# A fused two-layer transformer block on eight cores: residual turned ahead of its normalise, centred gate weights, and the second half's chain re-ordered

## The chip, the cores and the metric

One Trainium2 chip, 8 cores, one program on each. Time is device time in microseconds of the slowest core, the median of the runs. The cores do not talk to each other: each computes one batch entry with the tokens of one half first.

## What is computed

```
x = layernorm(x + L0_attn(x))     # 512 tokens x 256, 16 heads of 128, 4 key-value heads, elu+1 linear attention, then Wo
x = layernorm(x + L0_ffn(x))      # gate over 8 experts, the best one picked by token, rank-8 update
x = layernorm(x + L1_attn(x))     # 16 heads of 16, softmax over 256 keys
x = layernorm(x + L1_ffn(x))      # top 2 of 8 experts, with low-rank terms
...
L0_ffn:
  x_diff = x - select_mean_diff;  x_diff /= norm(x_diff)
  score = ((select_weight . x_diff) ** 2).sum(-1)
  gate = sigmoid(imp_slope * (score - imp_center))
  scale, idx = gate.max(), gate.argmax()
  out = (1 - scale) * x + scale * (bias[idx] + lora_degen[idx] . (lora_update[idx] . (x - debias[idx])))
```

The input is (4, 512, 256) in fp32, and the second layer reads it as four batches of 256 tokens with the two halves of the features rearranged, so that a core ends with 256 tokens' worth of output.

## The kernel before

A core handles 512 tokens in two halves (X = 0, 1) of two tiles of 128 each. TensorE (`pe`), ScalarE (`act`), VectorE (`dve`), GpSimd (`pool`) and SyncE (`sp`) each run a fixed list of steps; a step waits on counting semaphores, and each engine works strictly in the order written. fp32 products are made of three fp32r passes over a high and a low part: the high part is a copy by ScalarE, the low part a subtraction by VectorE or GpSimd. There are eight PSUM banks of 128 x 512; `last_read` remembers for each bank which semaphore frees it, and `take(i)` waits for it.

Stages in order of time: keys, values and the state of layer 0; queries; then the head loop `for i in range(32)`, in which `project(i)` adds head i (16 of half 0, then 16 of half 1) into `bank_y[X]`, `factor(i + 5)` spreads the inverse denominators, and `scaled_hi`, `scaled_lo` split the scaled queries. When the heads of a half are done, that half goes through a chain of small steps:

residual, statistics, `rstd` (GpSimd), `normalize(1)`, `turn_x1` (four transposes), `x1T_out`, `select` (the gate products with `fw`), `projections`, `squares`, `gate_scores`, `gate_exp`, `gate_pick`, `turn_hm`, `hmT_out`, `update`, `add_update`, statistics, `rstd`, `normalize(2)`, `turn_x2`, `x2T_out`, `x2T_rest`, `query_key`, `qk_out`, `qk_rest`, `place_quad`, `placed_out`.

The chain of half 0 is spread over steps 15 to 27 of the head loop, that of half 1 over what comes behind it. `query_key(0)` and `(1)` are the two parts of half 0, `query_key(2)` that of half 1; `value(X)` makes the values.

Then the attention loop of layer 1, `for u in range(51)`: step u makes the scores of the u-th pair of half and head (`score(u)`, 32 of them), VectorE takes their maxima (`maximum(u)`), and every fourth step these are turned and shifted into the queries by ScalarE (`shift_out`) and two small DMAs on SyncE's queue. 11 steps later (`LAG`) the turned scores are made, ScalarE takes the exponential, and every four steps `context`, `turn_context` and `context_out` gather a group of four heads. `GROUP_TURNS` is the order of the eight groups. `keep_busy(n, home)` issues n matmuls of 512 columns whose result nobody reads; `BUSY_AT` says at which steps and into which bank. Behind it come the output projection and the experts, `out_project`, `add_attention`, `turn_x3`, `expert_*`.

In the changed places the names are: `LO_BY_POOL` (which low parts GpSimd makes: all those of half 1), `X2_HOMES, QK_HOMES, V_HOMES` (banks), `constant_sums` (L552, sums over D of products of the gate weights with the mean differences), `fconst` (their copy, taken off in `projections`), `place_home`.

## Time and profile before

| | us |
|---|---|
| median of 3 runs | 187.75 (187.59 to 188.74) |
| the profiled execution | 187.4 |
| its span on the slowest core, core 1 | 185.6 |
| spans of cores 0 to 7 | 182.1, 185.6, 185.5, 182.6, 182.0, 182.4, 185.6, 183.5 |
| mean granted clock of cores 0 to 7 | 0.981, 0.972, 0.972, 0.976, 0.985, 0.981, 0.968, 0.967 |
| busy on core 1: TensorE, VectorE, ScalarE, GpSimd | 162.4, 121.7, 100.7, 49.0 |

The profile is one execution. All windows and timelines below are in microseconds from the start of the span, of core 1 unless another is named. A granted clock of 1.00 is 2.4 GHz, 0.50 is 1.2 GHz; a value between the two is a mean over a stretch with both.

### The profile page before, as it was taken

What the parts mean: (1) busy time and instruction counts of PE and PEld (TensorE: products, weight loads), DVE (VectorE), ACT (ScalarE), POOL (GpSimd) and SP (SyncE); (2) the same over time, 40 slices, a digit from 0 to 9 for tenths busy, and PEclk for the clock granted to TensorE, in tenths of its full rate; (3) what the DMA queues carried; (4) which work ended last, traced back from release to release, by engine and by line L of the source; (5) the groups of instructions that cost most, each with busy time, mean ns of one, the idle gap of its engine ahead of it and who ended that gap; (6) DMA issues with size and microseconds to landing.
All of it is one profiled execution on the core that took longest, in us unless ns stands there. A gap on an engine that the chain in (4) does not pass through costs nothing.

```text
span 185.6 us, 3440 instructions; the slowest of 8 cores (182.0 to 185.6 us)
## 1 busy us (share of the span) xinstructions
PE 162.4 (88%) x1183; PEld 129.7 (70%) x1183; DVE 121.7 (66%) x310; ACT 100.7 (54%) x246; POOL 49.0 (26%) x57
## 2 busy tenths in 40 slices
PE   7839998999998999997894886998899899899981
PEld 5627888997886889886793775765675555557860
DVE  0046995775688758669385556868557999346772
ACT  2044645787785876664545116453278877872220
POOL 2000966699301321256535110022000000010111
PEclk9975999999999999999799999999999999999999
DMA  6889985280000000000000000000000000000001
GB/s 178 232 280 213 282 283 174 106 348 7 0 0 0 4 0 0 4 0 0 2 5 0 0 0 0 4 0 4 0 5 2 2 5 7 2 4 0 0 4 57
DMA packets 5717, 10.26 MB, mean 55 GB/s; under 512 B 1852, under 2 KB 3268, under 8 KB 5572
## 3 DMA queue, kind: packets, MB, share of 16 engines
q1 hardware_dynamic: 5412, 8.99, 15.5%
q10 hardware_dynamic: 288, 1.05, 2.1%
q8 instruction: 10, 0.16, 0.3%
q14 instruction: 7, 0.06, 0.1%
HBM read 9.71 MB, written 0.26 MB: 54 GB/s over the span
## 4 chain that ended last, share of the span: by engine, by line
PE 63%; DVE 16%; issue 7%; ACT 5%; DMA 5%; POOL 1%; SPq 0%; POOLq 0%; DVEq 0%; ACTq 0%
PE bank L482 12%; PE bank L543 7%; DMA xT<-in_xT 5%; PE bank L675 4%; PE bank L513 4%; DVE nmax L1398 4%; PE bank L713 3%; PE bank L448 3%; PE bank L729 3%; PE bank L454 2%; PE bank L451 2%; PE bank L778 2%; PE bank L498 2%; PE bank L465 2%; PE bank L700 2%
## 5 line engine op out<-in xcount | busy, mean ns | idle before, releaser
L1398 DVE TENSOR_REDUCE nmax<-bank 128x2 f32<-128x512 f32 x32 | 21.7, 688 | 5.0 <-PE bank L675 4.6
L383 POOL TENSOR_TENSOR ln_rstd<-ln_mv,half 128x2 f32<-128x2 f32 (+1 forms) x8 | 5.0, 625 | 74.3 <-DVE ln_mv L1321 74.3
L1053 ACT ACTIVATE probs<-bank 128x512 f32<-128x512 f32 x32 | 18.3, 595 | 3.2 <-PE bank L700 2.8
L950 ACT ACTIVATE eq<-bank,bq_neg 128x256 f32<-128x256 f32 x32 | 15.1, 473 | 8.6 <-PE bank L482 7.9
L482 PE MATMUL bank<-xT_hi,wq_lo 128*128 128x256 f32 x64 | 19.5, 304 | 0.0
L1260 DVE SCALAR_TENSOR_TENSOR sq<-bank,bq,eq 128x256 f32<-128x256 f32 x32 | 15.2, 480 | 5.1 <-ACT eq L954 5.1
L482 PE MATMUL bank<-xT_lo,wq_hi 128*128 128x256 f32 x64 | 17.8, 278 | 0.0
L482 PE MATMUL bank<-xT_hi,wq_hi 128*128 128x256 f32 x64 | 17.8, 278 | 0.0
L1284 DVE TENSOR_TENSOR sq<-sq,bank 128x256 f32<-128x256 f32 x32 | 12.6, 408 | 7.8 <-PE bank L527 7.8
L675 PE MATMUL bank<-ks,qs 48*128 48x256 f32 x64 | 14.3, 321 | 2.2 <-DVE nmax L1398 1.3
L675 PEld LDWEIGHTS bank<-ks,qs 48*128 48x128 f32 x64 | 8.9, 185 | 9.2 <-issue 6.7
L365 POOL TENSOR_TENSOR wq_lo<-sq,wq_hi 128x1024 fp32r<-128x1024 f32 x4 | 9.9, 2484 | 20.0 <-ACT wq_hi L966 19.9
L371 POOL TENSOR_TENSOR s_lo<-sq,s_hi 128x256 fp32r<-128x256 f32 x12 | 8.8, 738 | 24.0 <-ACT s_hi L993 23.9
L543 PE MATMUL bank<-m_hi,s_late 128*128 128x256 f32 x64 | 14.4, 298 | 0.0
L700 PE MATMUL bank<-qs,ks 64*128 64x256 f32 x64 | 13.4, 323 | 0.3 <-ACT probs L1053 0.3
L954 ACT ACTIVATE eq<-eq 128x256 f32<-128x256 f32 x32 | 12.8, 407 | 0.1
L482 PEld LDWEIGHTS bank<-xT_hi,wq_lo 128*128 128x128 f32 x64 | 12.0, 188 | 1.0 <-issue 0.4
L482 PEld LDWEIGHTS bank<-xT_lo,wq_hi 128*128 128x128 f32 x64 | 12.0, 188 | 0.2
L482 PEld LDWEIGHTS bank<-xT_hi,wq_hi 128*128 128x128 f32 x64 | 12.0, 188 | 0.0
L371 POOL TENSOR_TENSOR s_late<-sq,s_late 128x256 fp32r<-128x256 f32 x12 | 8.8, 740 | 11.6 <-ACT s_late L993 11.6
L543 PEld LDWEIGHTS bank<-m_hi,s_late 128*128 128x128 f32 x64 | 11.2, 197 | 0.8 <-issue 0.8
L993 ACT ACTIVATE s_hi<-sq 128x256 fp32r<-128x256 f32 x16 | 6.6, 414 | 7.2 <-DVE sq L1284 7.2
(231 smaller groups left out, 438.9 us busy)
## 6 DMA issues: line engine op xcount, KB each, us to landing
sq<-in_wqT SPq DMA_DIRECT2D x4, 512.0 KB, 11.0
wo<-in_woT SPq DMA_DIRECT2D x1, 2048.0 KB, 16.7
raw<-in_wqkv SPq DMA_DIRECT2D x1, 768.0 KB, 5.4
raw<-in_win SPq DMA_DIRECT2D x1, 648.0 KB, 6.7
sq<-in_wkT ACTq DMA_DIRECT2D x1, 512.0 KB, 3.6
xT<-in_xT SPq DMA_DIRECT2D x2, 256.0 KB, 8.7
sq<-in_wvT ACTq DMA_DIRECT2D x1, 512.0 KB, 9.5
x<-in_x SPq DMA_DIRECT2D x1, 512.0 KB, 7.9
```

Of the source, the lines that this page charges most:

```text
L365: pool.tensor_tensor(wq_lo[:, :, chunk_q(c)], raw_q[:, :, chunk_q(c)], wq_hi[:, :, chunk_q(c)].bitcast(F32), ALU.subtract).then_inc(wq_lo_ ...
L371: pool.tensor_tensor(lo_slot(i), sq[:, n, half_tokens(X)], hi_slot(i).bitcast(F32), ALU.subtract).then_inc(s_lo_ready[1], 1)
L482: mm = pe.matmul(bank[home][:, 0:TH], lhs, rhs, start=m == 0, stop=m == 3 * KD - 1)
L543: mm = pe.matmul(bank_y[X][:, t * D:(t + 1) * D], lhs, rhs, start=n == 0 and m == 0 and t == 0, stop=n == H0 - 1 and m == 2, skip_group_ch ...
L675: return pe.matmul(bank_s[u % 2][:, t * TH:(t + 1) * TH], qs[rows_of(par, ROWS_S), slot, t * P:(t + 1) * P], ks[rows_of(par, ROWS_S), slot ...
L700: return pe.matmul(bank_st[u % 2][:, t * TH:(t + 1) * TH], ks[rows_of(par, ROW_TILE), slot, key], qs[rows_of(par, ROW_TILE), slot, :], sta ...
L950: act.activation(eq[:, i % EXP_RING, :], bank[query_home(i)][:, 0:TH], ACT.Relu, bias=bq_neg[:, h:h + 1], scale=-1.0).then_inc(eq_capped, 1)
L954: act.activation(eq[:, i % EXP_RING, :], eq[:, i % EXP_RING, :], ACT.Exp, scale=-1.0).then_inc(eq_ready, 1)
L1053: act.activation(probs[:, u % PROBS, :], bank_st[u % 2][:, :], ACT.Exp, scale=SCALE1).then_inc(p_ready, 1)
L1260: dve.scalar_tensor_tensor(out=sq[:, n, half_tokens(X)], in0=bank[query_home(i)][:, 0:TH], scalar=bq1[:, h:h + 1], in1=eq[:, i % EXP_RING, ...
L1284: dve.tensor_tensor(sq[:, n, half_tokens(X)], sq[:, n, half_tokens(X)], bank[factor_home(i)][:, 0:TH], ALU.mult).then_inc(scaled, 1)
L1398: dve.tensor_reduce(nmax[:, u // 4, :, u % 4], bank_s[u % 2][:, :].rearrange("p (t n) -> p t n", t=TPH), AX.X, ALU.max, negate=True).then_ ...
```

## The change

It has these parts.

1. `turn_x1` turns the residual sum `x`, not the normalised `xf`, and waits for `res_ready`. The mean is taken out of the gate weights: `constant_sums` makes the sum of each column of `fw` over D as well, and VectorE subtracts a 256th of it from `fw`. `projections` multiplies by the inverse deviation and subtracts `fconst`, one instruction per 128 tokens.
2. `update` goes into one bank per 128 tokens and signals each; `add_update`, merge, `rstd` and `normalize(2)` of half 0 run by 128 tokens, and `turn_x2` of half 0 is in two parts.
3. The steps of half 0's chain are moved forward in the head loop, `turn_x2` and `query_key(0)` into it (28, 29). The low parts of heads 30 and 31 are made by VectorE.
4. `select(1)`, `query_key(1)`, `value` and the later steps of half 1's chain are moved into and along the attention loop, with other banks, and ScalarE's and VectorE's copies in another order.
5. `GROUP_TURNS` takes the four groups of half 0 first. `rescale`, `out_project(0)`, `add_attention` and `keep_busy` have other steps.

```diff
+LATE_LO = 2 * H0 - 2
-GROUP_TURNS = ((0, 0), (0, 1), (0, 2), (1, 0), (1, 1), (0, 3), (1, 2), (1, 3))
+GROUP_TURNS = ((0, 0), (0, 1), (0, 2), (0, 3), (1, 0), (1, 1), (1, 2), (1, 3))
-        X2_HOMES, QK_HOMES, V_HOMES = (3, 0), (4, 5, 1), (7, 0)
+        X2_PARTS = ((3, 0, 1), (2, 1, 1), (1, 2, 2))
+        X1_HOMES, HM_HOMES, UPDATE_HOMES, QK_HOMES, V_HOMES = (0, 7), (0, 7), ((1, 5), (1, 7)), (4, 7, 5), (0, 0)
...
-            return LO_BY_POOL[i // H0][i % 4]
+            return LO_BY_POOL[i // H0][i % 4] if i < LATE_LO else 0
...
-            rstd(2, 0, half_tiles(0))
+                if i == 28:
+                    for t in range(TPH):
+                        rstd(2, t, slice(t, t + 1))
             rstd(1, 1, half_tiles(1))
-            rstd(2, 1, half_tiles(1))
+            rstd(2, 2, half_tiles(1))
...
             def constant_sums():
-                for k in range(KD):
-                    mm = pe.matmul(bank_n[:, 0:W0], ones_pp[:, :], fprod[:, k, :], start=k == 0, stop=k == KD - 1)
+                for i, rows in enumerate((fprod, fw)):
+                    for k in range(KD):
+                        mm = pe.matmul(bank_n[:, i * W0:(i + 1) * W0], ones_pp[:, :], rows[:, k, :], start=k == 0, stop=k == KD - 1)
...
             def turn_x1(X):
-                pe.wait_ge(x1_ready, TPH * (X + 1))
-                turn(xf, TPH * X, TPH, 0).then_inc(x1T_done, 1)
+                pe.wait_ge(res_ready, X + 1)
+                turn(x, TPH * X, TPH, X1_HOMES[X]).then_inc(x1T_done, 1)
...
             def update(X):
                 for t in range(TPH):
-                    mm = pe.matmul(by_k(1)[:, t, :], hmT[:, t * P:(t + 1) * P], down0[:, :], start=True, stop=True)
-                mm.then_inc(up_done, 1)
+                    take(UPDATE_HOMES[X][t])
+                    pe.matmul(bank[UPDATE_HOMES[X][t]][:, 0:D], hmT[:, t * P:(t + 1) * P], down0[:, :], start=True, stop=True).then_inc(up_done, 1)
...
-                if i == 19:
+                if i == 17:
                     turn_x1(0)
-                if i == 20:
+                if i == 18:
                     select(0)
-                if i == 26:
+                if i == 23:
                     turn_hm(0)
-                if i == 27:
+                if i == 24:
                     update(0)
-            turn_x2(0)
-            keep_busy(BUSY, 5)
-            query_key(0)
+                if i == 28:
+                    turn_x2(0)
+                    turn_x2(1)
+                if i == 29:
+                    query_key(0)
+            place_quad(0)
             turn_x1(1)
-            query_key(1)
-            select(1)
-            place_quad(0)
...
+                if u == 0:
+                    select(1)
                 if u == 1:
-                    value(0)
-                if u == 2:
+                    query_key(1)
+                if u == 3:
+                    place_quad(QUAD)
+                if u == 4:
                     turn_hm(1)
-                if u == 3:
+                if u == 5:
                     update(1)
-                    place_quad(QUAD)
-                if u == 6:
-                    turn_x2(1)
                 if u == 7:
+                    turn_x2(2)
+                if u == 9:
                     query_key(2)
+                if 7 <= u <= 10:
+                    value_part(0, u - 7)
-                if u == 9:
+                if u == 11:
                     place_quad(2 * QUAD)
-                if 10 <= u <= 13:
-                    value_part(1, u - 10)
-                if u == 37:
+                if 14 <= u <= 17:
+                    value_part(1, u - 14)
+                if u == 39:
                     out_project(0)
-                if u == 41:
+                if u == 42:
                     turn_x3(0)
...
             def x1T_out(X):
-                if X:
-                    act.wait_ge(pr_done, X)
+                act.wait_ge(*((pr_done, X) if X else (place_ready, 1)))
...
-                if i == 19:
+                if i == 17:
                     x1T_out(0)
-                if i == 20:
+                if i == 18:
                     squares(0)
-                if i == 22:
                     gate_exp(0)
-                if i == 26:
+                if i == 21:
                     hmT_out(0)
             x2T_out(0)
+            x2T_out(1)
+            qk_out(0)
+            placed_out(0)
             x1T_out(1)
-            qk_out(0)
+            placed_out(1)
+            placed_out(2)
             squares(1)
+            placed_out(3)
+            gate_exp(1)
             qk_out(1)
-            for n in range(4):
-                placed_out(n)
-                if n == 2:
-                    gate_exp(1)
...
-                if u == 1:
+                if u in (3, 4, 5, 6):
+                    placed_out(u + 1)
+                if u == 4:
                     hmT_out(1)
-                if u == 3:
-                    placed_out(4)
-                    placed_out(5)
-                if u == 4:
+                if u == 7:
+                    x2T_out(2)
+                if u == 9:
+                    qk_out(2)
+                if u == 10:
                     value_out(0)
-                    placed_out(6)
-                    placed_out(7)
-                if u == 6:
-                    x2T_out(1)
-                if u == 7:
-                    qk_out(2)
-                if 9 <= u <= 12:
-                    placed_out(u - 1)
-                if u == 14:
+                if u in (11, 12):
+                    placed_out(u - 3)
+                if u == 12:
+                    placed_out(10)
+                    placed_out(11)
+                if u == 18:
                     value_out(1)
...
-                dve.tensor_tensor(pr[:, :, :], by_k(1)[:, :, 0:W0], over_tiles(fconst[:, :], TPH), ALU.subtract).then_inc(pr_ready, 1)
+                dve.wait_ge(rstd_ready[1], X + 1)
+                for t in range(TPH):
+                    T_ = TPH * X + t
+                    dve.scalar_tensor_tensor(out=pr[:, t, :], in0=by_k(1)[:, t, 0:W0], scalar=ln[1]["rstd"][:, T_:T_ + 1], in1=fconst[:, :],
+                                             op0=ALU.mult, op1=ALU.subtract).then_inc(pr_ready, 1)
...
-                    dve.wait_ge(fconst_ready, 1)
+                    dve.scalar_tensor_tensor(out=fw[:, :, :], in0=over_tiles(bank_n[:, W0:2 * W0], KD), scalar=-1 / D, in1=fw[:, :, :],
+                                             op0=ALU.mult, op1=ALU.add).then_inc(fconst_ready, 1)
+                    dve.wait_ge(fconst_ready, 2)
...
-                if i == 20:
+                if i == 18:
                     projections(0)
                     gate_scores(0)
-                if i == 23:
+                if i == 20:
                     gate_pick(0)
-            add_update(0)
-            merge(2, half_tiles(0))
-            normalize(2, 0, xf, xf, range(0, TPH), x2_ready)
+                if i == 24:
+                    add_update(0)
+                if i in (25, 26):
+                    normalize(2, i - 25, xf, xf, (i - 25,), x2_ready)
+                if i in (27, 28):
+                    scaled_lo(i + 3)
+            x2T_rest(0)
+            x2T_rest(1)
+            qk_rest(0)
             residual(1)
             residual_stats(1)
             merge(1, half_tiles(1))
-            x2T_rest(0)
+            maximum(0)
             normalize(1, 1, xf, x, range(TPH, NT), x1_ready)
-            qk_rest(0)
-            qk_rest(1)
-            projections(1)
-            gate_scores(1)
-            maximum(0)
-            gate_pick(1)
...
-                if u in (19, 23, 31, 39):
-                    rescale((19, 23, 31, 39).index(u))
+                if u in (23, 27, 31, 35):
+                    rescale((u - 23) // 4)
+                if u == 0:
+                    projections(1)
+                    gate_scores(1)
                 if u == 2:
+                    qk_rest(1)
+                    gate_pick(1)
+                if u == 5:
                     add_update(1)
-                    merge(2, half_tiles(1))
-                if u == 4:
-                    normalize(2, 1, xf, xf, range(TPH, NT), x2_ready)
-                if u == 6:
-                    x2T_rest(1)
                 if u == 7:
+                    normalize(2, 2, xf, xf, range(TPH, NT), x2_ready)
+                if u == 8:
+                    x2T_rest(2)
+                if u == 10:
                     qk_rest(2)
-                if u == 37:
+                if u == 39:
                     add_attention()
-                if u == 39:
+                if u == 41:
                     normalize(3, 0, xk, xk, (0,), x3_ready)
...
-BUSY = 4
-BUSY_AT = {1: (7, 5), 3: (5, 2), 5: (4, 1), 6: (3, 1), 8: (6, 5), 10: (1, 6), 12: (1, 1), 14: (2, 1)}
+BUSY_AT = {2: (4, 1), 4: (5, 1), 6: (5, 5), 8: (3, 5), 10: (3, 6), 11: (2, 1), 13: (2, 1)}
```

## Rows read from the trace of the kernel before

**Rows 1.** Windows by stage: stretch, its length, busy by engine, clock, DMA.

```profile
84.00:116.00 32.00, 23.98 (x181) 21.84 (x179) 20.66 (x65) 13.23 (x43) 11.46 (x16) 0.95 0.00 1
90.00:94.00 4.00, 3.96 (x21) 3.69 (x20) 1.60 (x6) 1.60 (x6) 1.79 (x3) 0.57 0.01 2
116.00:136.60 20.60, 18.90 (x121) 13.32 (x121) 14.24 (x37) 8.69 (x23) 2.20 (x3) 1.00 0.01 2
136.60:157.00 20.40, 18.96 (x194) 11.54 (x194) 17.28 (x45) 16.43 (x36) 0.00 (x0) 1.00 0.02 4
```

**Rows 2.** The chain of waits: start, length, what.

```profile
37.58 0.60 PE bank L552 x4
...
88.93 0.63 PE bank L558 x4
89.56 0.71 PE bank L543 x6
...
90.53 2.15 PE bank L573 x8
...
101.75 0.14 issue
...
108.96 1.67 PE bank L614 x12
...
112.19 0.79 ACT squared L1006 x4
...
114.44 0.76 PE bank L633 x15
...
116.03 0.51 PE bank L675 x4
...
161.45 1.06 PE bank L760 x4
```

**Rows 3.** Timeline of the first half's chain.

```profile
86.63 0.74 ACT L993 ACTIVATE s_late<-sq 128x256 fp32r<-128x256 f32 x2 [1.23 <-DVE sq L1284]
...
87.12 1.52 POOL L371 TENSOR_TENSOR s_late<-sq,s_late 128x256 fp32r<-128x256 f32 x2
87.24 1.55 DVE L1327 TENSOR_SCALAR xf<-x,ln_mv,ln_rstd 128x256 f32<-128x256 f32 x2
...
93.52 0.29 DVE L1351 TENSOR_REDUCE gt_score<-pr 128x16 f32<-128x128 f32 x1
...
94.84 0.17 DVE L1358 TENSOR_SCALAR gt_zc<-gt_z 128x16 f32<-128x16 f32 x1
...
99.43 0.38 PE L581 MATMUL bank<-ident,hm 128*72 128x128 f32 x2 [1.34 <-DVE hm L1371]
...
101.89 1.10 PE L590 MATMUL bank<-down,hmT 72*128 72x256 f32 x4 [1.37 <-ACT hmT L1014]
```

**Rows 4.** Timeline of the second half's chain and the start of step 11.

```profile
105.01 0.70 POOL L383 TENSOR_TENSOR ln_rstd<-ln_mv,half 128x2 f32<-128x2 f32 x1 [2.73 <-DVE ln_mv L1321]
...
112.33 1.09 PE L573 MATMUL bank<-fw,x1T 128*128 128x136 f32 x8
...
117.34 0.17 DVE L1363 TENSOR_SCALAR gt_e<-gt_e 128x16 f32<-128x16 f32 x1
...
119.17 0.29 DVE L1371 TENSOR_TENSOR hm<-pr,hm 128x128 f32<-128x128 f32 x1
...
126.15 0.72 DVE L1327 TENSOR_SCALAR xf<-xf,ln_mv,ln_rstd 128x256 f32<-128x256 f32 x2
...
135.32 1.27 ACT L1029 ACTIVATE ks<-bank,ones_rows 128x512 fp32r<-128x512 f32 x2 [0.89 <-PE bank L633]
...
136.61 0.38 PE L700 MATMUL bank<-qs,ks 64*128 64x256 f32 x1
```

**Rows 5.** The residual add on core 1, then on core 4.

```profile
L1307 DVE TENSOR_TENSOR x<-bank,x x2: 678/680/683, 84.5 to 106.4; 128x512 f32<-128x512 f32 x2
...
L1307 DVE TENSOR_TENSOR x<-bank,x x2: 678/681/684, 80.3 to 101.3; 128x512 f32<-128x512 f32 x2
```

More of the change, by code:

```diff
@@ L211, in program, with x2_part, x2_parts_of @@
         bank_s, bank_st, bank_c, bank_ct, bank_t = bank[2:4], (bank[4], bank[6]), bank[5], bank[1], bank[7]
[L213 removed]
+        X2_PARTS = ((3, 0, 1), (2, 1, 1), (1, 2, 2))
+        X1_HOMES, HM_HOMES, UPDATE_HOMES, QK_HOMES, V_HOMES = (0, 7), (0, 7), ((1, 5), (1, 7)), (4, 7, 5), (0, 0)
+        def x2_part(n):
+            home, t0, tiles = X2_PARTS[n]
+            return home, slice(t0 * P, (t0 + tiles) * P), bank[home][:, 0:KD * tiles * P].rearrange("p (k n) -> p k n", k=KD)
+        def x2_parts_of(X):
+            return 2 + X
         def by_k(i):
@@ L494, in norm @@
                 if j == js[0] and n_set == 0:
-                    pe.wait_ge(fconst_ready, 1)
+                    pe.wait_ge(fconst_ready, 2)
                 pe.wait_ge(sq_ready, H0 * X + G0 * (j + 1))
@@ L561, in turn_x1 @@
             def turn_x1(X):
-                take(0)
-                pe.wait_ge(x1_ready, TPH * (X + 1))
-                turn(xf, TPH * X, TPH, 0).then_inc(x1T_done, 1)
-                last_read[0] = (x1T_ready, X + 1)
+                take(X1_HOMES[X])
+                pe.wait_ge(res_ready, X + 1)
+                turn(x, TPH * X, TPH, X1_HOMES[X]).then_inc(x1T_done, 1)
+                last_read[X1_HOMES[X]] = (x1T_ready, X + 1)
             def select(X):
@@ L589, in update, with turn_x2 @@
                 for t in range(TPH):
-                    mm = pe.matmul(by_k(1)[:, t, :], hmT[:, t * P:(t + 1) * P], down0[:, :], start=True, stop=True)
-                mm.then_inc(up_done, 1)
-                last_read[1] = (r2_ready, TPH * (X + 1))
-            def turn_x2(X):
-                home = X2_HOMES[X]
+                    take(UPDATE_HOMES[X][t])
+                    pe.matmul(bank[UPDATE_HOMES[X][t]][:, 0:D], hmT[:, t * P:(t + 1) * P], down0[:, :], start=True, stop=True).then_inc(up_done, 1)
+                    last_read[UPDATE_HOMES[X][t]] = (r2_ready, TPH * X + t + 1)
+            def turn_x2(n):
+                home, t0, tiles = X2_PARTS[n]
                 take(home)
-                pe.wait_ge(x2_ready, TPH * (X + 1))
-                turn(xf, TPH * X, TPH, home).then_inc(x2T_done, 1)
-                last_read[home] = (x2T_lo_ready, X + 1)
+                pe.wait_ge(x2_ready, t0 + tiles)
+                turn(xf, t0, tiles, home).then_inc(x2T_done, 1)
+                last_read[home] = (x2T_lo_ready, n + 1)
             def query_key(i):
@@ L996, in x1T_out @@
                 act.wait_ge(x1T_done, X + 1)
-                if X:
-                    act.wait_ge(pr_done, X)
-                act.activation(x1T[:, :, :], by_k(0), ACT.Copy).then_inc(x1T_ready, 1)
+                act.wait_ge(*((pr_done, X) if X else (place_ready, 1)))
+                act.activation(x1T[:, :, :], by_k(X1_HOMES[X]), ACT.Copy).then_inc(x1T_ready, 1)
             def squares(X):
@@ L1013, in hmT_out, with x2T_out @@
                 act.wait_ge(hmT_done, X + 1)
-                act.activation(hmT[:, :], bank[0][0:U0, 0:TH], ACT.Copy).then_inc(hmT_ready, 1)
-            def x2T_out(X):
-                act.wait_ge(x2T_done, X + 1)
+                act.activation(hmT[:, :], bank[HM_HOMES[X]][0:U0, 0:TH], ACT.Copy).then_inc(hmT_ready, 1)
+            def x2T_out(n):
+                home, tok, turned = x2_part(n)
+                act.wait_ge(x2T_done, n + 1)
                 act.wait_ge(q_done, HALVES * H0)
-                act.activation(x2T_hi[:, :, half_tokens(X)], by_k(X2_HOMES[X]), ACT.Copy).then_inc(x2T_hi_ready, 1)
+                act.activation(x2T_hi[:, :, tok], turned, ACT.Copy).then_inc(x2T_hi_ready, 1)
             def qk_out(i):
@@ L1380, in add_update @@
                     T_ = TPH * X + t
-                    dve.scalar_tensor_tensor(out=xf[:, T_, :], in0=xf[:, T_, :], scalar=keep[:, t:t + 1], in1=by_k(1)[:, t, :],
+                    dve.wait_ge(up_done, T_ + 1)
+                    dve.scalar_tensor_tensor(out=xf[:, T_, :], in0=xf[:, T_, :], scalar=keep[:, t:t + 1], in1=bank[UPDATE_HOMES[X][t]][:, 0:D],
                                              op0=ALU.mult, op1=ALU.add).then_inc(r2_ready, 1)
@@ L1386, in add_update, with x2T_rest @@
                     stats(2, xf, (T_,))
-            def x2T_rest(X):
-                dve.wait_ge(x2T_hi_ready, X + 1)
-                dve.tensor_tensor(x2T_lo[:, :, half_tokens(X)], by_k(X2_HOMES[X]), x2T_hi[:, :, half_tokens(X)].bitcast(F32), ALU.subtract).then_inc(x2T_lo_ready, 1)
+                    if X == 0:
+                        merge(2, slice(T_, T_ + 1))
+                if X:
+                    merge(2, half_tiles(X))
+            def x2T_rest(n):
+                home, tok, turned = x2_part(n)
+                dve.wait_ge(x2T_hi_ready, n + 1)
+                dve.tensor_tensor(x2T_lo[:, :, tok], turned, x2T_hi[:, :, tok].bitcast(F32), ALU.subtract).then_inc(x2T_lo_ready, 1)
             def qk_rest(i):
@@ L1581, in _ @@
                     scale(i + LOOK)
-                if i + LOOK - 1 < HALVES * H0 and not lo_by_pool(i + LOOK - 1):
+                if i + LOOK - 1 < LATE_LO and not lo_by_pool(i + LOOK - 1):
                     scaled_lo(i + LOOK - 1)
```

19 lines of the change are left out of this document (8 added, 11 removed).

## The prediction

> **What bounds the kernel now.** I read the windows by stage first, their busy times and the granted clock of TensorE: from 84 to 116 TensorE is busy 24.0 of 32 us, from 116 to 136.6 18.9 of 20.6, and from 136.6 to 157, where TensorE and VectorE share the attention loop, 19.0 of 20.4 beside 17.3 on VectorE; the clock is below 1.00 in the first of them alone, at 0.57 from 90 to 94, which is mostly the lower of its two levels, 1.2 instead of 2.4 GHz [rows 1]. So the slack is in the first of these stretches: there engines wait for each other in a chain of small steps (turn, gate, pick, update, normalise, turn), once for each half of the tokens. Then the chain of waits gives the steps of that chain in order [rows 2], the timelines the waits inside it [rows 3, 4], and the line of the residual add gives its two places on a core: 84.5 and 106.4 on core 1, 80.3 and 101.3 on core 4, so 21.9 and 21.0 us apart [rows 5]. The reader should see that the first attention score starts at 116.0 [rows 2], that both halves' chains lie ahead of step 11 of the loop (136.6, [rows 4]), and that step 11 is where the pace of the steady loop begins.
>
> I work along core 1, the slowest, whose own run took 187.4 us for a span of 185.6; the median of the runs is 187.75. All differences are made on the 187.4 and added to the median.
>
> **Part 1, the constants: +0.6 us.** constant_sums gets a second pair of matmuls of the same size. The pair took 0.60 as four pieces on the chain [rows 2], with TensorE full around it. VectorE's added instruction there (128x272 out of PSUM) lies in idle time of VectorE. Bounds: 0.3 (some cover) to 1.0 (the norm matmul behind fconst_ready is held too).
>
> **Part 2, the first half's chain.** Now the residual itself is turned, so the turn waits for res_ready (about 85.2) and no longer for statistics, GpSimd's power, and a normalise that took 1.55 us, while GpSimd was busy from 87.12 for 1.52 [rows 3]. But ScalarE copies x1T only behind scaled_hi(22), which ended at 87.4 [rows 3]. So the copy runs 87.3 to 87.9, select starts at 88.0, against 90.53 [rows 2]; TensorE stands idle some 1.4 us in front of it. Select took 2.15 on the half clock [rows 2] and 1.09 at full [rows 4]; I take 1.1. Projections (two instructions, 0.6) wait for it until 89.1. The squares take 0.8 to 0.9 [rows 2] and still need the normalised x1 (88.8), so they end at 90.4; from the score sum to the clipped logit are 1.5 us [rows 3]: 91.9. gate_exp follows at once. scale(24) and (25) and the pick (117.34 to 119.46, 2.1 us [rows 4], 2.6 where GpSimd is busy) give hm at about 95.0. hmT_out waits on ScalarE behind scaled_hi(26) and sum_rows(0) until 96.6; before, TensorE waited 1.34 for hm and 1.37 for that copy [rows 3]. Update 1.1, ready by 128 tokens at 97.2 and 97.8; adding, statistics and merges to 99.6; GpSimd's power is 0.70 each [rows 4], two of them in front of scaled_lo(29). The first normalise meets the second power: I add 0.3. x2 is ready at 101.4; TensorE has meanwhile done heads 24 to 28 at 0.71 each [rows 2]. ScalarE is held by two centre_rows to 102.8, so query_key(0) can start at 104.1, after an idle 1.5. It takes 1.5 to 1.67 [rows 2], heads 30 and 31 1.4, and y is complete at 107.4 with 0.1 for each wake-up of TensorE (the 0.14 between a copy's end and the update it releases, [rows 2]): the second residual is 1.0 later than before. Price of the moved turn and query_key (2.1 us of TensorE) ahead of heads 30 and 31.
>
> That 0.3 is drawn from two rows: a normalise of two instructions took 1.55 us beside a working GpSimd [rows 3], another 0.72 [rows 4]. The Trainium skill, "SBUF — State Buffer", § Who interferes with whom, says that a tensor_scalar of this kind and a GpSimd instruction exclude each other for the whole of an instruction; by that rule the trace agrees, and without it the sum here would be 0.3 us lower.
>
> **Part 3, first score.** Behind y: place_quad(0) 0.76, then ScalarE's key and query copies. From the start of placing to the first score it took 1.6 us [rows 2]; so it comes at 107.4 + 1.6 = 109.0, against 116.0. Query_key(1), select(1), and value(0) are no longer in front. Gain **7.1 us**, bounds 5.5 to 8.
>
> **Part 4, the ramp, steps 0 to 10.** The second half's chain now runs inside the loop, and each step of it stands in the queues between the maxima (VectorE) and the placed copies (ScalarE). Worked through in the order of the queues, from the residual's end at 108.1: x1 at 110.8; squares behind two placed copies to 111.8; logit 113.3; qk_out(1) behind gate_exp; maximum(1), (2), qk_rest(1), then the pick to 117.5; turn_hm, the keep_busy of five, score 5, update to 120.8; add and statistics; x2 at 125.0, against 126.9 [rows 4]. TensorE idles about 1 us ahead of place_quad(QUAD), 1 ahead of turn_hm(1) and 2 ahead of turn_x2(2). After it TensorE is full: turn 0.6 [rows 2], three scores, query_key(2) 1.5, four value parts at 0.4, six keep_busy matmuls: 6.5 us, where the old order needed 9.2 from the same turn to step 11, with two waits in it. Step 11 starts at 131.5: gain 5.1, so the ramp **gives back 2.0**. Bounds: 0.5 (no in-order delay) to 4 (x2 no earlier than now and 1 us more behind it).
>
> **Part 5, steps 11 to 18: gives back 1.95.** place_quad(2*QUAD), 0.76, comes after step 11 instead of before it, and three more value parts (1.1 us) lie behind it; a keep_busy less gives 0.2, and 0.2 to 0.3 us in each four steps are idle and hide as much again. Then the four copies of the placed keys (1.27 us for two [rows 4]) stand between the exponentials 1 and 2, and turned score 4 has to wait about 1.1 less 0.25. Bounds 1 to 3.
>
> **Part 6, loop and tail.** Groups of half 0 first: one result of half 1 (three small instructions) moves out of the time of the maxima, where VectorE is 85% busy [rows 1]: -0.4 (bounds 0 to -0.8). out_project(0), 1.06 us [rows 2], is two steps later; its chain (add, statistics, power, normalise, turn) still meets the last exponentials: +0.2 (0 to 1.1). The moved rescales, 4 before and 4 now, and the shift DMAs, the same eight issues in the same queue, cost nothing as long as the lag of 11 steps covers them, 1 us each if it did not. scaled_lo of heads 30 and 31 on VectorE: 0.7 us, hidden by ScalarE's centre_rows; bare, 0.7.
>
> **Sum.** 0.6 - 7.1 + 2.0 + 1.95 - 0.4 + 0.2 = -2.75. That is core 1 at full clock throughout, though. Before, it had one drop of the clock to 1.2 GHz; core 4, without one between the two residuals, needed 0.9 us less there [rows 5]. TensorE's idle stretches are moved, not gone (about 1.4, 1.8, 0.5 and 1.5 us in the first half, 1, 1 and 2 in the ramp), and the slowest of eight cores counts. I put half of such a drop's cost of 1 us on top: **-2.25, so 185.5 us**.
>
> **Rivals.** (a) *The second half's chain decides.* x2 of half 1 comes only 1.9 us earlier (with the 0.6 of part 1: 1.3). If what follows it costs what it costs now, the whole gain is 1.3: **186.4**. For it: the chain of waits runs through that chain from 121 to 136. Against: the queues behind it are repacked by 2.7 us. (b) *The ramp is free:* TensorE's waits are filled and the gain at the first score stays, less part 5: 0.6 - 7.1 + 1.95 - 0.2 = -4.75, **183.0**. For it: 24 of 32 us busy. Against: VectorE's strict order. (c) *Slower: the clock.* In the ramp TensorE idles 4 us of 12, and keep_busy matmuls were re-dealt. If the clock drops to 1.2 GHz there, each stretch like that of 90 to 94 loses 4 x (1 - 0.57) = 1.7 us of TensorE [rows 1], of which I count 1.5. With one such drop in the first half and two in the ramp: -2.75 + 4.5 = +1.75, **189.5**. It decides from the second drop that meets no wait of TensorE's own. Against: TensorE now has scores in between. (d) *It does not do what it says:* select still starts at 90 because of the ScalarE queue, and heads 30 and 31 end 2 us later; then the gain at the score is 5, the sum -0.65, and with the clock's 0.5 the total is **187.6**.
>
> **How the numbers follow.** Forecast 0.42, (a) 0.22, (b) 0.15, (c) 0.08, (d) 0.13. One per cent (185.9 or 189.6) is about what a measurement of this kernel tells from no change. Faster by over 1%: the lower two thirds of the forecast's own spread, (b), and two fifths of (a), whose 186.4 lies just behind the bound: 0.28 + 0.15 + 0.09 = 0.52. Slower: half of (c) and a quarter of (d), 0.07. Within: 0.41. Range 183.0 to 187.8: from (b) to (d), leaving out (c) and the far ends of part 4.
>
> **What the new profile would show.** Select(0) at about 88.6 on core 1's scale, the second residual add 23.5 us behind the first and the first score some 1.6 us behind that; x2 of half 1 some 17 us behind the second residual; step 11 about 22.5 us behind the first score; a wait at turned score 4 for an exponential; the last score to the end as before. Wrong would be: a granted clock below 1 in the ramp, a ScalarE queue longer than I wrote it, or waits of TensorE for maxima in the steps 3 to 7.

## The result: 3.4% slower

| | median (range), us | runs |
|---|---|---|
| before | 187.67 (187.15 to 188.74) | 4 |
| after | 194.25 (193.35 to 208.1) | 4 |

In some executions one die or both run at a lower granted clock throughout, whatever the kernel (here in the one of 208.1, and near 0.8 in most of those on the two chips of e5 to e8 and f1 to f4), so the ratios and the medians that are said to count leave these out, with those 1.5% above the fastest of their kernel, and of those two chips only cores or dies with a clock over 0.9 are read.

The ratio is **1.034, 95% interval 1.029 to 1.038: slower**, where 185.5 was forecast. The profiled execution took 194.12 us. Every core is longer, and the clock is lower on every one (before: 182.1 to 185.6 us, 0.967 to 0.985):

```profile
core 0: 190.8 us, clock 0.936
core 1: 187.4 us, clock 0.962
core 2: 191.2 us, clock 0.943
core 3: 192.3 us, clock 0.928
core 4: 189.6 us, clock 0.935
core 5: 190.8 us, clock 0.945
core 6: 189.7 us, clock 0.935
core 7: 190.1 us, clock 0.946
```

The page's slices of core 3, the slowest, each 4.8 us (busy tenths, then the granted clock):

```profile
PE   7669999999989999979698888789779999879991
PEclk9969999999999999999669996975966999999999
```

Behind the load (around 12 us) the clock is down in four stretches, around 96, 118, 130 and 144 us. The windows show what they do to TensorE (length, busy of TensorE, its loads, VectorE, ScalarE, GpSimd, clock, DMA):

```profile
84.00:116.00 32.00, 26.51 (x190) 23.22 (x188) 23.68 (x76) 15.53 (x51) 9.02 (x13) 0.89 0.01 2
...
112.00:116.00 4.00, 3.21 (x27) 2.10 (x26) 3.66 (x15) 1.39 (x5) 0.00 (x0) 1.00 0.00 0
116.00:118.00 2.00, 1.35 (x5) 1.20 (x6) 1.90 (x7) 1.08 (x4) 0.00 (x0) 0.70 0.00 0
118.00:120.00 2.00, 2.00 (x6) 1.02 (x6) 0.11 (x1) 0.00 (x0) 0.00 (x0) 0.50 0.00 0
120.00:124.00 4.00, 3.85 (x15) 2.12 (x13) 3.15 (x8) 1.61 (x5) 0.78 (x2) 0.97 0.01 2
124.00:126.00 2.00, 0.09 (x1) 0.12 (x2) 1.68 (x5) 0.00 (x0) 1.07 (x2) 1.00 0.01 4
126.00:128.00 2.00, 2.00 (x12) 1.63 (x13) 0.52 (x1) 0.60 (x1) 0.35 (x1) 0.76 0.00 0
128.00:134.00 6.00, 6.00 (x25) 4.76 (x24) 1.47 (x3) 0.87 (x2) 0.00 (x0) 0.51 0.00 1
...
140.00:148.00 8.00, 7.49 (x41) 4.46 (x41) 2.00 (x5) 3.13 (x7) 0.00 (x0) 0.57 0.00 1
148.00:160.00 12.00, 11.31 (x120) 6.68 (x118) 10.84 (x30) 9.53 (x23) 0.00 (x0) 1.00 0.01 4
```

Each of the last three drops begins 0.2 to 1.1 us behind an idle time of TensorE, and the work queued behind the wait then runs at 1.2 GHz. Before, the stretches 116 to 136.6 and 136.6 to 157 had 1.00 on core 1 [rows 1]. What TensorE waited for stands in the timeline (its idle time and what ended it in brackets):

```profile
116.65 0.47 PE L594 MATMUL bank<-ident,hm 128*72 128x128 f32 x2 [0.89 <-DVE hm L1392]
...
125.92 0.63 PE L571 MATMUL bank<-ident,xf 128*128 128x128 f32 x4 [1.93 <-DVE xf L1344]
...
137.55 0.69 ACT L1045 ACTIVATE ks<-bank,ones_rows 128x512 fp32r<-128x512 f32 x1 [0.71 <-PE bank L645]
...
138.61 1.84 ACT L1045 ACTIVATE ks<-bank,ones_rows 128x512 fp32r<-128x512 f32 x3
...
140.51 0.44 PE L694 MATMUL bank<-ident,nmax_parts 128*8 128x128 f32 x2 [2.33 <-ACT ks L1045]
```

The first two are `turn_hm(1)` and the second half's `turn_x2`, which the prediction had as idle times of 1 and 2 us. The third it didn't have. `turn_max(2)` stands in step 13 and writes to bank 7, and bank 7 is also the home of placed copy 11, the last of four that ScalarE makes in a row. So TensorE waits 2.33 us for a copy whose data nobody needs yet.

The chain of waits, at the places of [rows 2], and the first half's normalise, at that of [rows 3]:

```profile
34.79 1.01 PE bank L565 x8
...
85.66 1.18 PE bank L586 x8
...
103.34 1.66 PE bank L626 x12
...
106.72 0.74 PE bank L645 x13
...
108.31 0.48 PE bank L687 x2
...
169.58 1.07 PE bank L772 x4
```

```profile
84.77 1.52 POOL L381 TENSOR_TENSOR s_late<-sq,s_late 128x256 fp32r<-128x256 f32 x2
84.89 1.55 DVE L1344 TENSOR_SCALAR xf<-x,ln_mv,ln_rstd 128x256 f32<-128x256 f32 x2
```

### Where the time went, by stage

From the profiled executions I took six stages, each core by itself and then the mean of the cores. They begin at the first residual add: to the second residual, to the first score, to the first turned score (step 11), to the last score (step 31), to the last turned score (step 42), to the end. Comparing stages leaves out when a core gets going (the first residual add is at 79.4 to 84.5 us from core to core).

| us | to residual 2 | to score | ramp | steps 11 to 31 | to last turned | to end | sum |
|---|---|---|---|---|---|---|---|
| before | 22.11 | 9.61 | 21.17 | 19.45 | 10.07 | 19.49 | 101.90 |
| after | 23.84 | 1.85 | 25.85 | 25.62 | 10.79 | 20.71 | 108.66 |
| e1 bank 7 last | 22.84 | 1.84 | 26.36 | 21.67 | 10.79 | 20.30 | 103.80 |
| e2 filled ramp | 23.54 | 1.84 | 22.30 | 25.08 | 10.79 | 20.74 | 104.29 |
| e3 both | 23.21 | 1.87 | 22.30 | 22.21 | 10.79 | 20.31 | 100.69 |
| e4 filled first half too | 22.50 | 1.87 | 22.31 | 21.82 | 10.78 | 20.36 | 99.64 |
| g2 e4 with staggered copies | 22.51 | 1.86 | 22.30 | 21.31 | 10.79 | 20.34* | 99.11 |
| g1 g2 with the old group order | 22.49 | 1.84 | 22.30 | 22.15* | 10.08 | 19.49 | 98.35 |
| g3 before, filled | 20.95 | 9.62 | 20.62 | 19.40 | 10.10 | 19.45 | 100.14 |
| g4 g3 with the new group order | 20.98 | 9.62 | 20.6* | 19.30 | 10.80 | 20.34 | 101.6 |

*Of the cores without a drop of the clock there: five (g2), four (g1) and four (g4) of the eight.

The ramp and steps 11 to 31 hold most of the loss. The gain at the first score is there: 9.61 became 1.85.

### The profile page after: what moved, and what is told of

The parts are those of the page before. It is cut to its first block, busy times and chain, and to the rows that moved or that the text cites. A ratio compares the mean times of both kernels' runs of the same rounds, so it can differ in the third digit from the quotient of the medians.

```text
span 192.3 us, 3440 instructions; the slowest of 8 cores (187.4 to 192.3 us)
## 1 busy us (share of the span) xinstructions
PE 168.0 (87%) x1178; PEld 133.6 (69%) x1178; DVE 121.5 (63%) x316; ACT 101.1 (53%) x247; POOL 48.7 (25%) x56
## 4 chain that ended last, share of the span: by engine, by line
PE 65%; DVE 17%; issue 6%; ACT 5%; DMA 5%; POOL 1%; SPq 0%; POOLq 0%; DVEq 0%; ACTq 0%
PE bank L494 12%; PE bank L555 8%; DMA xT<-in_xT 5%; PE bank L687 4%; DVE nmax L1424 4%; PE bank L525 4%; PE bank L725 4%; PE bank L741 4%; PE bank L660 3%; PE bank L460 2%; PE bank L626 2%; PE bank L466 2%; PE bank L790 2%; PE bank L463 2%; PE bank L510 2%
## 5 line engine op out<-in xcount | busy, mean ns | idle before, releaser
L393 POOL TENSOR_TENSOR ln_rstd<-ln_mv,half 128x1 f32<-128x1 f32 (+1 forms) x9 | 5.5, 608 | 86.0 <-DVE ln_mv L1338 86.0
L687 PE MATMUL bank<-ks,qs 48*128 48x256 f32 x64 | 16.4, 349 | 1.1 <-DVE nmax L1424 0.9
L687 PEld LDWEIGHTS bank<-ks,qs 48*128 48x128 f32 x64 | 10.3, 204 | 9.0 <-issue 6.6
L712 PE MATMUL bank<-qs,ks 64*128 64x256 f32 x64 | 14.3, 338 | 1.7 <-ACT probs L1069 1.7
L555 PE MATMUL bank<-m_hi,s_late 128*128 128x256 f32 x64 | 13.9, 286 | 0.0
L712 PEld LDWEIGHTS bank<-qs,ks 64*128 64x128 f32 x64 | 8.9, 196 | 3.9 <-ACT probs L1069 3.2
L555 PE MATMUL bank<-m_hi,s_lo 128*128 128x256 f32 x32 | 10.8, 336 | 0.0
```

What stands on the lines that cost most here:

```text
L555: mm = pe.matmul(bank_y[X][:, t * D:(t + 1) * D], lhs, rhs, start=n == 0 and m == 0 and t == 0, stop=n == H0 - 1 and m == 2, skip_group_ch ...
L687: return pe.matmul(bank_s[u % 2][:, t * TH:(t + 1) * TH], qs[rows_of(par, ROWS_S), slot, t * P:(t + 1) * P], ks[rows_of(par, ROWS_S), slot ...
L712: return pe.matmul(bank_st[u % 2][:, t * TH:(t + 1) * TH], ks[rows_of(par, ROW_TILE), slot, key], qs[rows_of(par, ROW_TILE), slot, :], sta ...
```

## The experiments

"Filled" means that `keep_busy` matmuls (0.26 to 0.28 us of TensorE each: nine took 2.35 and five 1.42; their result is read by nobody) stand ahead of an instruction that TensorE waits at.

**Which of the two waits, and is it the wait or the clock: e1 to e3.** Ratios are to the kernel before on the same chip (187.86 us there over the five runs that count, 188.39 over all seven).

```
e1   place_home(n): (6, 4, 5, 0, 0, 6, 4, 5, 0, 1, 5, 7) -> (6, 4, 5, 0, 0, 6, 4, 5, 7, 1, 5, 0)
e2   if u == 4:  + keep_busy(5, 1)      # moved here from BUSY_AT, behind it before
                   turn_hm(1)
     if u == 7:  + keep_busy(9, 1)
                   turn_x2(2)
e3   both
```

> The changed kernel with two banks exchanged in the last four places of place_quad: key copy 8 is read from bank 7 and copy 11 from bank 0, so that the turn of the maxima at step 13, which needs bank 7, no longer waits for the last of four copies on ScalarE (2.33 us of idle TensorE in the changed kernel). Theory A (the loss is TensorE's clock: each long idle stretch in the ramp is followed by some 4 to 7 us at half clock): the drop at 140 to 147 goes with the wait, 2 us for the wait and 2 us for the clock, 194.2 becomes about 190.5. Theory B (the loss is the order of the queues, the clock a bystander): the wait alone, 192.2. Theory C (the wait is covered, as ScalarE's four copies must be done anyway before the next exponentials): no change, 194.2.

Measured: 189.67, ratio 1.012 (1.001 to 1.022). Steps 11 to 31 fell by 3.95 us, on all cores: theory A, of the wait and the clock behind it. The copy that `turn_max(2)` waits for is now the first of the four.

> The changed kernel with the idle stretches of TensorE filled by matmuls nobody reads: the five of step 4 go ahead of turn_hm(1) instead of behind it, and nine new ones go ahead of turn_x2(2) in step 7. The wait at step 13 stays. Theory A: the granted clock between the second residual and step 11 is near 1.00, x2 of the second half comes 2 to 3 us earlier and the total falls by 3 to 5 us, to about 190. Theory B: the five moved matmuls take 1 us off the chain of half 1, the nine may add up to 0.5: 193 to 194.

Measured: 189.41, ratio 1.012 (1.003 to 1.020). The ramp took 22.3 on each of the eight cores, at full clock: theory A. These are windows of core 1, its slowest:

```profile
112.00:116.00 4.00, 3.47 (x30) 2.56 (x32) 3.58 (x14) 1.50 (x6) 0.00 (x0) 1.00 0.00 0
116.00:120.00 4.00, 3.93 (x31) 2.55 (x25) 3.72 (x14) 2.49 (x8) 0.00 (x0) 1.00 0.00 0
120.00:124.00 4.00, 3.89 (x17) 2.50 (x16) 3.33 (x11) 0.89 (x4) 1.39 (x2) 1.00 0.01 4
124.00:128.00 4.00, 4.00 (x23) 2.96 (x22) 1.88 (x4) 0.60 (x1) 0.84 (x1) 1.00 0.00 0
```

The hm and x2 that TensorE waits for come no sooner by a matmul that fills the wait. What changed is above all that the granted clock stays at 1.00; the ramp is 3.55 us shorter. In e1, whose ramp isn't filled, it took 24.4 to 27.3 from core to core, in steps of 24.4, 25.8 and 27.3, about 1.45 apart, at a mean granted clock of 0.93 (core 6), 0.87 (core 5) and 0.81 (core 1). One such step is the price of a short drop, and the prediction's 1.5.

Not all of the 3.55 is clock, as e2 also takes the five matmuls out from behind `turn_hm(1)`. One step of 1.45 less than 24.4 would be 22.95 for the unfilled ramp at full clock, so I put some 0.65 us down to the five; that is an estimate, and no run moves them alone.

> Both of the former edits in one kernel. Theory A: no stretch of TensorE idle over 1 us remains between the second residual and step 18, the clock in the ramp is 1.00, and the total is that of my forecast, 185 to 187. Theory B: 191 to 192. If it ends near 185.5, the sums of the forecast were right and the clock alone was the missed term.

Measured: **185.31, ratio 0.989 (0.983 to 0.995)**: 1.1% below the kernel before, with an interval clear of 1. The two add up (-3.55 and -3.4 in their stages): theory A. That it ends beside the forecast's 185.5 does not show that the forecast's sums were right; g1 to g4 below show that they were not.

**The first half's chain: e4.** Six, seven and six more ahead of `select(0)`, `turn_hm(0)` and `query_key(0)`.

> As the kernel with both edits, and in the first half also six matmuls nobody reads ahead of select(0), seven ahead of turn_hm(0) and six ahead of query_key(0), where TensorE stood idle 1.4, 1.8 and 1.5 us by the forecast. Theory A: the drop at 90 to 100 goes too, 1 to 1.5 us less than with both edits, 184 to 185.5. Theory B: no gain, or up to 1 us slower, since some of the 19 matmuls (0.22 us each) end behind the thing waited for.

Measured: 184.79, ratio 0.988 (0.980 to 0.997). The first stage is 22.5 on every core where it was 22.4 to 24.5 in e3, 0.7 us less in the mean of the profiled cores. By the median and by the mean span of all cores in all four runs (181.7 both times) e4 isn't told from e3.

**Smaller parts: e5 to e8, and again as f1 to f4.** e5 and f1 are e4 with the copies 8 to 11 one per step (steps 11 to 14) and banks 7, 0, 5, 1 (g2 below is the same kernel). e6 and f2 are the kernel before with 23 busy matmuls in the first half's chain. e7 and f4 are e3 whose first `turn_x1` waits for `x1_ready`, as before. e8 and f3 are e1 without any busy matmul in the loop.

```
e5   if 11 <= u <= 14: placed_out(u - 3)      # for u in (11, 12): placed_out(u - 3); u == 12: placed_out(10), (11)
     place_home(n): ... 7, 0, 5, 1 at its end;  BUSY_AT 13: (2, 1) -> (2, 0)
e6   if i == 19: + keep_busy(5, 1)   turn_x1(0)
     if i == 26: + keep_busy(6, 1)   turn_hm(0)
     if i == 27: + keep_busy(6, 5)   update(0)
     + keep_busy(3, 5)   turn_x2(0)   keep_busy(BUSY, 5) -> keep_busy(BUSY + 3, 5)   query_key(0)
e7   pe.wait_ge(res_ready, X + 1)  ->  pe.wait_ge(*((res_ready, 2) if X else (x1_ready, TPH)))
e8   BUSY_AT = {}
```

> The kernel with all fills, and the four key copies of half 1 (1.85 us for three in one piece behind exponential 1) dealt out one to a step, 11 to 14, with the banks in the order 7, 0, 5, 1 so that each is free when it is next used. What is left of idle TensorE in the ramp is a wait of 0.68 and one of 0.18 around step 14, and on some cores a drop of the clock behind them. If these waits are exposed: 0.5 to 1 us less than 184.8, so 184.0. If ScalarE's copies only move and the loop is bound by VectorE's maxima behind them: the same, 184.8.

> The kernel before, unchanged but for 23 matmuls nobody reads in the idle stretches of its first half: 5 ahead of turn_x1(0), 6 ahead of turn_hm(0), 6 ahead of update(0), 3 ahead of turn_x2(0), 3 more ahead of query_key(0). It tells what of the filled kernels' gain is the fills alone. If the gain is the re-ordering, as my sums have it (2.75 us at full clock): the old order with fills ends at 186.5 to 187.5, 2 us or more behind the filled new order. If the gain is the clock alone: within 0.5 us of it, 185.

> The changed kernel with the bank exchange and the two fills of the ramp, in which the first half's turn waits for the normalised x1 again (3.7 us later than the residual), the data turned being the residual still. It prices the part of the change that gives its name. By my part 2 select then starts 2.5 us later, but the squares end only at 90.4 anyway, so the gate's logit moves by 1.2 to 1.5 and the idle of TensorE ahead of select takes the rest: 1.2 to 2.5 us more than the 185.3 with the early turn, 186.5 to 187.8. If half 0's chain is covered by heads 24 to 31, no change: 185.3.

> The changed kernel with the bank exchange and no keep_busy in the attention loop at all (24 matmuls of 512 columns less, 5.2 us of TensorE). Theory A (idle TensorE is paid for with the clock): slower than the 189.7 of the exchange alone, 192 to 196, with a granted clock of 0.90 to 0.93. Theory B (queues and amount of work): faster, by the share of the 5.2 us that stood on the chain, 187 to 188.

Measured, with f1 to f4 as the repeat: medians of 203.2, 200.3, 204.8 and 202.7 against 201.2 before, and in the repeat 202.0, 199.1, 204.3 (f4) and 202.2 (f3) against 200.2. These say nothing of the order. By the mean core span of undisturbed dies (before 184.7 and 184.0): e5 181.1 and f1 181.3 (one die each), e6 182.8 and f2 182.2 (two and five dies), e7 185.8 and f4 185.2 (two each). The stagger takes 0.35 us off steps 11 to 31 (21.3 on f1's undisturbed cores and in g2, against 21.7).

The late turn costs 3.4 us against e3 in the stages (to residual 2: 26.60 against 23.21), more than the 1.2 to 2.5 expected. But every undisturbed core of e7 and f4 also had a drop of the clock in that stage, the shortest of them (25.84) one, which in e3 is worth some 1.0 (22.5, 23.4, 24.5). At full clock the late turn therefore costs about 2.4, an estimate. It prices a turn that waits at its new place in the queue, with `select` and the heads behind it; it does not price the old order, in which it stood two steps later.

Without any busy matmul (f3, four cores at a clock of 0.92 to 0.93) the ramp took 24.55, **less than e1's 26.36** with 20 of them in it. Steps 11 to 31 took 22.9 to 25.9 on these cores, though, against e1's 21.7, so that the six stages come to 104.7 us against e1's 103.8, with 5.2 us less of matmuls. That is between the two theories. Core 0 of f3 in the ramp:

```profile
112.00:116.00 4.00, 3.25 (x24) 2.11 (x25) 3.66 (x16) 1.76 (x5) 0.00 (x0) 0.59 0.02 4
116.00:120.00 4.00, 2.71 (x10) 1.43 (x8) 2.85 (x8) 1.61 (x5) 0.39 (x1) 0.50 0.01 2
120.00:124.00 4.00, 1.99 (x8) 1.79 (x9) 1.80 (x6) 0.60 (x1) 1.81 (x3) 0.50 0.01 2
124.00:128.00 4.00, 4.00 (x17) 3.25 (x17) 1.98 (x3) 0.37 (x1) 0.00 (x0) 0.50 0.00 0
```

In e1 the five busy matmuls behind `turn_hm(1)` ran at half clock and stood in front of the next score, where in e2 the same five stand in the wait:

```profile
117.00 0.61 PE L594 MATMUL bank<-ident,hm 128*72 128x128 f32 x2 [0.89 <-DVE hm L1392]
117.26 2.48 PE L741 MATMUL bank<-m_hi 128*128 128x512 f32 x5
```

```profile
116.75 1.42 PE L741 MATMUL bank<-m_hi 128*128 128x512 f32 x5
```

> The kernel with all fills and the staggered key copies again, since its first run fell on a chip on which every kernel, the one before too, ran at 0.82 of the clock. There its undisturbed cores took 180.2 to 181.7 us, against 180.3 to 182.3 without the stagger. If the last waits of 0.68 and 0.18 were exposed: 184.0 to 184.4. If not: 184.8.

> The kernel before with 23 filling matmuls in its first half again. In its first run the undisturbed cores took about 182 us, where those of the kernel before took about 184.8. So I now expect 185 to 185.5, within 0.7 us of the filled new order: then nearly all of what fills and new order gain together is the clock, and the new order by itself is worth under 1 us, not the 2.75 of my sum. If the sum was right: 186.5 to 187.5.

> The changed kernel with the bank exchange and no keep_busy in the attention loop again. Theory A: slower than the exchange alone (189.7), 191 to 194, though it has 5.2 us less of matmuls. Theory B: 187 to 188. In its first run the two undisturbed cores took 184.1 and 188.0 us, which lies between the two; this run decides.

> The changed kernel with exchange, ramp fills and the first half's turn held back until x1 is normalised, again. In its first run the undisturbed cores took 184.4 to 188 us, against 180.8 to 184.1 with the early turn. By part 2 of the forecast 1.2 to 2.5 us more than 185.3; by those cores nearer 3, that is 188, with a lower clock between 84 and 110 as the likely reason for the rest.

**Where the rest of the forecast gain went: g1 to g4.** By the sums of the stages e4 is only 0.5 us below the filled kernel before (g3; 0.7 without e4's one core with a drop).

```
g1 = g2 with the group order and steps of before; g4 = g3 with the new ones:
     GROUP_TURNS ..., (0, 2), (1, 0), (1, 1), (0, 3), ...   <->   ..., (0, 2), (0, 3), (1, 0), (1, 1), ...
     rescale at 19, 23, 31, 39   <->   23, 27, 31, 35
     out_project(0), add_attention 37; normalize(3) 39; turn_x3 41   <->   39; 41; 42
```

> The staggered and filled version of the changed kernel (as g2_stagger beside it), with one part of the change undone: the order of the eight groups, the steps of rescale, out_project(0), add_attention, normalize(3) and turn_x3 are those of the kernel before. In the stage table the new order takes 0.7 us longer from the last score to the last turned score and 0.8 longer from there to the end. Theory 1 (the new order of groups pays for this: the first output projection and its chain come two steps later): both stages return to about 10.1 and 19.5, the kernel is 1.3 to 1.5 us faster than g2_stagger, less up to 0.4 that a result of half 1 costs in the steps of the maxima. Theory 2 (my forecast: the order of groups is worth 0.4 and costs 0.2): within 0.3 us of g2_stagger. Theory 3 (the tail is longer because the loop's other steps are packed tighter): the two stages keep 10.8 and 20.3.

> The changed kernel with place_home's last four in the order 7, 0, 5, 1, the last four placed copies one per step in steps 11 to 14, the busy matmuls of steps 4 and of the first half's chain moved ahead of the waits. It is the reference for g1_old_turns. Theory: 22.5, 1.85, 22.3, 21.4, 10.8 and 20.3 us in the stages behind the first residual, spans about 181.3 on undisturbed cores, against 184.0 for the kernel before.

> The kernel before with 23 busy matmuls in the first half's chain, nothing else. Theory 1 (the clock drop of the first half is what they save): the two residuals 21.0 apart on every core, spans about 182.2, 1.5 to 2 us under the kernel before. Theory 2 (the saving seen in single dies was chance): 184.

> The kernel of g3_before_fill with the new order of groups and the new steps of rescale, out_project(0), add_attention, normalize(3) and turn_x3, and nothing else of the change. Theory 1 (this part alone costs the tail): 1.3 to 1.5 us slower than g3_before_fill, in the two stages behind the last score. Theory 2 (my forecast, -0.4 and +0.2): 0.2 faster. Theory 3 (only together with the rest of the change): no difference within 0.3.

Measured on one chip, with the medians that count and the kernel before at 186.99: g1 184.29 (four of ten runs), ratio 0.989 (0.982 to 0.996); g2 184.97 (eight of ten), 0.993 (0.989 to 0.998); g3 185.32 (six of ten), 0.991 (0.986 to 0.996); g4 186.93 (eight of eleven), 1.002 (0.998 to 1.006). Mean core spans of undisturbed dies: 181.1, 181.2, 181.9, 183.3, before 183.8. So g3 answers e6 and f2: theory 1, with 20.95 between the residuals and 1.9 us gained by filling alone.

The new group order costs the two last stages 0.7 and 0.9 us, in both pairs: theory 1. In the old kernel it is that much slower (1.4 by mean core spans, g4 against g3); in the new one steps 11 to 31 take half of it back. In g3 (first) the output projection runs between turned scores; in g4 the last exponentials and then the whole little chain behind the projection are on the chain of waits, bare:

```profile
159.99 0.44 PE bank L700 x4
160.42 1.06 PE bank L760 x4
161.48 0.43 PE bank L700 x2
161.91 0.37 PE bank L721 x2
```

```profile
164.28 1.08 PE bank L760 x4
165.38 0.44 DVE xk L1451
165.84 0.44 DVE bn_all L1319
166.65 0.57 POOL ln_rstd L383
167.24 0.42 DVE xk L1331
167.80 0.41 PE bank L558 x2
```

In steps 11 to 31 it is worth 0.1 in g4 but 0.8 in g2. There the old order has a wait of its own (g1, core 1), since step 12 is then the first of half 1 and wants keys that are only being copied:

```profile
130.06 0.38 PE L687 MATMUL bank<-ks,qs 48*128 48x256 f32 x1 [0.78 <-ACT ks L1051]
131.86 0.72 PE L741 MATMUL bank<-m_hi 128*128 128x512 f32 x2 [0.75 <-ACT ks L1051]
```

On the other four of g1's cores these steps took 23.6 to 27.8 us, at a lower clock. So g1, 0.8 below g2 at full clock, is told from it neither by mean core spans (181.1 and 181.2) nor by the ratios, and misses the 1.3 to 1.5 us expected. g2 pays its own drop in the tail: cores 3, 6 and 7 took 23.4 to 23.5 from the last turned score to the end and the other five 20.3 to 20.4, with the same waits of 0.68, 0.68 and 0.47 on core 3 and core 0. Core 3:

```profile
160.00:164.00 4.00, 3.16 (x26) 1.78 (x26) 1.92 (x7) 1.79 (x4) 0.56 (x1) 0.79 0.00 0
164.00:168.00 4.00, 4.00 (x21) 3.27 (x14) 1.09 (x6) 0.69 (x3) 0.00 (x0) 0.50 0.00 0
168.00:172.00 4.00, 3.56 (x22) 3.14 (x20) 2.86 (x12) 0.77 (x2) 0.00 (x0) 0.85 0.00 0
```

Filling alone, in the kernel before (g3, f2), gives most of what e3, e4 and g2 give. So the best of the new order is 0.7 or 0.8 us of mean core span (g2, g1) ahead of the old one with its waits filled (g3), and by the ratios the two are not told apart.

## Why the prediction was wrong

By the sums of the stages the change made things 6.76 us slower: -1.03 from the re-ordering at full clock (g2 against g3), -1.76 for the drops that the kernel before has itself (before against g3), and **+9.55 for longer waits and lower clock** (after against g2). Of the 9.55 some 6 us are clock (2.9 in the ramp, 1.3 in the first half, 1.5 in steps 11 to 31, 0.4 in the tail) and 3.4 waits and misplaced matmuls (2.4 for the bank, 0.35 for the copies in a row, 0.65 for the five); the shares of the clock in the ramp and in steps 11 to 31 are estimates.

**The step that failed** is the end of the sum, "I put half of such a drop's cost of 1 us on top". The idle times of 1 and 2 us in the ramp were in part 4, in their places, and were counted for their own length; their effect on the clock was taken as one half drop for the whole kernel. Filling took 3.55 us off the ramp (e2; some 2.9 of it the clock) and 1.3 off the first half. Every core of the changed kernel had one or two drops in its ramp, at a cost of one to three steps of 1.45. Rival (c) named the mechanism, its place and a price of 1.5 for a drop, which is what e1's steps of 1.45 show, but got 8% for "TensorE now has scores in between": scores that are queued behind the wait don't fill it. Its 189.5 was still 4.8 too low, 3.95 of that for the second miss.

**The wait that was missed** is in part 5. It followed ScalarE's four copies to the exponential and so to turned score 4, and not to bank 7, whose reader they also are. That bank was in the diff's neighbourhood: `place_home` was unchanged, and copy 11 stood in step 12 before too, but the three copies ahead of it, one to a step before, had moved down to steps 11 and 12, and `turn_max(2)` in step 13 now waits for the last of all four. With swapped homes the stage is 3.95 us shorter (e1): a bare wait of 2.4 (the lowest core of e2, 24.1, against 21.7), the other 1.5 clock.

**Luck in e3.** By the ratio e3 is 1.1% below the kernel before, about the 1.2% of the forecast. But by the stages, where it is 1.2 us below the kernel before, it is 0.55 above the same kernel before with its waits filled (g3): what it gains is that it pays less for drops than the kernel before, which loses 1.76 to its own. At full clock the change is worth -1.03, or -0.6 with part 1, and not -2.75.

**Point by point at full clock** (g2 and g3):

- Part 1, constants, +0.6 (ahead of the stages). From the first of these matmuls to the first residual it is 47.0 us on three full-clock cores of g3 and 47.4 on four of g2: +0.4. The chain shows 1.01 for eight pieces against 0.60 for four.
- Part 2, select 3.5 behind the first residual: 3.55. TensorE's idle time ahead of turn_hm(0), 1.8: 1.83 on core 3. The second residual 22.9 behind the first by this part (the 23.5 of the forecast's last paragraph adds the 0.6 of part 1, which lies ahead of both): 22.5 filled, 23.84 unfilled. The normalise of 1.55 us beside GpSimd's 1.52 is again there. The same form took 0.72 where GpSimd was idle for most of it [rows 4]. The Trainium skill, "SBUF — State Buffer", § Who interferes with whom, says that a `tensor_scalar` of this kind and a GpSimd instruction can exclude each other for the whole of an instruction; the rows agree.
- Part 3, gain 7.1. From the first residual to the first score 24.4 against 30.6: 6.2, and 7.3 against before with its drop (31.7). The forecast mixed the two: core 1's 21.9 us between residuals [rows 5] held a drop of 0.9, which was booked here as gained. Placing to score 1.59 (106.72 to 108.31), as forecast.
- Part 4, the ramp gives back 2.0: measured 1.7 with the waits filled, so the sum of the walk through the queues held; 4.7 in the changed kernel itself.
- Part 5, 1.95, and part 6's -0.4: together 1.55, measured 1.9 (g2) or 2.3 (homes swapped only).
- Part 6, tail +0.2, bounds to 1.1: measured **+1.58**, outside. The lateness of out_project(0) isn't covered by the last exponentials; both are on the chain. After the clock and the bank this is the largest miss.

Rival (b), a ramp that gives nothing back, was not met even with the waits filled (1.7). Rival (a) was not met either: filled, step 11 comes 22.3 us behind the first score, and the gain at that score is kept but for 1.7. Nor was (d): select started where it was forecast. The sum was worked on core 1 alone, and so had to guess what drops do on the other seven.

## What to carry to other kernels

When steps are moved, list every idle stretch of TensorE in the new order and ask what stands in front of it: independent matmuls *ahead* of the waiting instruction held the clock here, the same ones behind it lengthened the path. Look for waits among the users of a bank that the diff doesn't touch, as its last reader may have moved. And before crediting a re-ordering, fill the waits of the old order: here that alone gave 1.9 of the 2.6 us of mean core span that the filled new order (g2) gained.

## What the runs showed of the hardware

- An idle stretch of TensorE of 0.89 us, behind 4 us in which it was busy 3.21, was followed by 1.2 GHz (116 to 120, clock 0.70 and 0.50). Like waits bring a drop on one core and none on another: g2's cores 3 and 0 in the tail, with the same three waits, 23.5 against 20.3 us. The Trainium skill, "TensorE: Matmul & The Clock Gate", § A second HAM failure mode: psum-queue depth-cycling, tells of short and frequent idle times between groups of matmuls that make the clock swing; the rows here agree that short ones can.
- The cost of lower clock came in steps of some 1.45 us. Unfilled ramps took 24.3 to 24.4, 25.8 to 25.9 and 27.2 to 27.4 us on the sixteen cores of after and e1, nothing in between; filled ones 22.2 to 22.4 on all forty of e2, e3, e4, g1 and g2.
- What stays open: which of several like waits brings the drop on a given core, and so why steps 11 to 31 of g1 take 22.1 us on one core and 27.8 on another.
